# Packed weights, stacking copies on another queue, and a new order of the gate chain in a gated normalization kernel

## The diff under test

The weights are laid out on the host in one array with the constants, which one transfer on ScalarE's queue brings, together with the selectors; the sync queue then holds loads and stores only. ScalarE also issues the stacking copies. On TensorE and VectorE the gate chain of batch 0 stands ahead of most of batch 1's statistics in program order.

```diff
+            act.dma_start(con[:, :], packed).then_inc(weights, 16)
+            act.dma_start(sel[:, :, :], selectors).then_inc(selectors_loaded, 16)
             act.wait_ge(cleared, 1)
             nc.scalar.activation(warm[:, :], half_neg[:, 0:1], ACT.Sigmoid)
-            act.wait_ge(weights, 16 * WEIGHT_DMAS)
             mean_squares(0)
+            act.wait_ge(weights, 16)
             gate(0)
             part(0, 0)
+            stack(0, 0)
             part(0, 1)
+            stack(0, 1)
+            stack(0, 2)
...
             part(1, 0)
+            stack(1, 0)
             copy_s(0, CH - 1, 0)
             part(1, 1)
+            stack(1, 1)
+            stack(1, 2)
             add_mean(0, CH - 3, 0)
             add_mean(0, CH - 3, 1)
             copy_s(0, CH - 1, 1)
```

Sync engine (`load_weights()` is removed; it issued 15 small transfers):

```diff
-            for i in range(IN_FLIGHT):
+            for i in range(CH):
                 load(0, i)
-                if i == 1:
-                    sp.dma_start(con[:, :], consts).then_inc(consts_loaded, 16)
-            load_weights()
-            for i in range(IN_FLIGHT, CH):
-                load(0, i)
-            sp.dma_start(sel[:, :, :], selectors).then_inc(selectors_loaded, 16)
-            for i in range(UNTIL_STACK):
-                load(1, i)
-            stack(sp, 0)
-            for i in range(UNTIL_STACK, RING - CH):
+            for i in range(RING - CH):
                 load(1, i)
...
             for i in range(FREED, CH):
-                if i == CH - TURN + 1:
-                    stack(sp, 1)
                 store(0, i)
```

VectorE, then TensorE:

```diff
             means(0)
+            relu(0)
+            weigh(0)
             stats(1, 0, 0)
-            relu(0)
-            stats(1, 0, 1)
-            weigh(0)
-            stats(1, 1, 0)
             rest(0)
             last_part(0)
-            stats(1, 1, 1)
-            stats(1, 2, 0)
+            stats(1, 0, 1)
             out_weights(0)
-            stats(1, 2, 1)
+            for m in range(BLOCKS, BLOCKS + 3):
+                stats(1, *divmod(m, BLOCKS))
             for n in range(PIECES):
                 compress(0, 0, n)
-            stats(1, 3, 0)
+            for m in range(BLOCKS + 3, BLOCKS * (EARLY - 1) + 1):
+                stats(1, *divmod(m, BLOCKS))
```

```diff
-            pe.wait_ge(consts_loaded, 16)
+            pe.wait_ge(weights, 16)
             for i in range(CH):
                 for n in range(PIECES):
                     stats(0, i, n)
 
-            pe.wait_ge(weights, 16 * WEIGHT_DMAS)
             pe.wait_ge(prepared, 1)
             pe.wait_ge(ones_set, 1)
             group_sums(0)
+            squeeze(0)
+            excite(0)
+            whole(0)
             for n in range(PIECES):
                 stats(1, 0, n)
-            squeeze(0)
-            stats(1, 1, 0)
-            excite(0)
-            stats(1, 1, 1)
-            whole(0)
+            spread_rstd(0)
             for n in range(PIECES):
-                stats(1, 2, n)
-            spread_rstd(0)
-            stats(1, 3, 0)
+                stats(1, 1, n)
 
             pe.wait_ge(selectors_loaded, 16)
             for n in range(PIECES):
                 spread_s(0, 0, n)
-            stats(1, 3, 1)
+            for i in range(2, EARLY):
+                for n in range(PIECES):
+                    stats(1, i, n)
             pe.wait_ge(wout_done, WOUT)
```

More of the change, by code:

```diff
@@ L67 @@
 GROUP_C, GROUP_F, FOLD, THR, NEG_THR, ONE = 0, P, 2 * P, 2 * P + C, 2 * P + C + 1, 2 * P + C + 2
-NCONST = ONE + 1
-EARLY_DMAS = 5 + SIDES
-WEIGHT_DMAS = EARLY_DMAS + HALVES * (1 + 2 * BLOCKS)
+W1H = ONE + 1
+W1F = W1H + HALVES * OC
+W2 = W1F + OC
+B1, B2, WFC = W2 + C, W2 + C + 1, W2 + C + 2
+WBASE = WFC + 1
+NPACK = WBASE + BLOCKS * HALVES * C
 def shape_constants():
     p = np.arange(P)
-    consts = np.zeros((P, NCONST), np.float32)
+    consts = np.zeros((P, W1H), np.float32)
     consts[:, GROUP_C:GROUP_C + P] = (p[:, None] // GROUP == p[None, :] // GROUP) / NTOT
@@ L86, in shape_constants, with packed_weights @@
     return consts
+def packed_weights(w1, b1, w2, b2, wf, bf, wf2, bf2):
+    packed = np.zeros((P, NPACK), np.float32)
+    packed[:, 0:W1H] = shape_constants()
+    w1t, wf2t = np.transpose(w1), np.transpose(wf2)
+    for h in range(HALVES):
+        packed[h:P:HALVES, W1H + h * OC:W1H + (h + 1) * OC] = w1t
+    for side in range(SIDES):
+        packed[side * C:(side + 1) * C, W1F:W1F + OC] = w1t
+    packed[0:OC, W2:W2 + C] = np.transpose(w2)
+    packed[0:OC, B1] = b1
+    packed[0:C, B2] = b2
+    packed[0:C, WFC] = wf[0]
+    packed[C, WFC] = bf[0]
+    for k in range(BLOCKS):
+        for h in range(HALVES):
+            row, col = (k * HALVES + h) * KROWS, WBASE + (k * HALVES + h) * C
+            packed[row:row + NTHR, col:col + C] = wf2t
+            packed[row + NTHR, col:col + C] = bf2
+    return packed
 def row_selectors():
@@ L99, in row_selectors, with build @@
     return pick.astype(mybir.dt.np(BF16))
-def build(nc, x, w1t, b1, w2t, b2, wf, bf, wf2t, bf2, consts, selectors, out):
+def build(nc, x, packed, selectors, out):
     with ExitStack() as ctx:
@@ L124, in build @@
         sel = sb("sel", [SK + 1, SROWS, P], BF16)
[L125 to L129, removed]
+        con = sb("con", [P, NPACK])
+        w1h = con[:, W1H:W1F].rearrange("p (h o) -> p h o", h=HALVES)
+        w1f = con[:, W1F:W2]
+        w2 = con[0:OC, W2:W2 + C]
+        wbase = con[:, WBASE:NPACK].rearrange("p (k h c) -> p k h c", k=BLOCKS, h=HALVES)
         wout = sb("wout", [P, B, BLOCKS, C, HALVES])
-        vec = sb("vec", [C + 1, 3])
         masks = [zin[:, :].bitcast(BF16), pair_sum[:, 0].bitcast(BF16)]
-        b1c, b2c, wfc = vec[0:OC, 0:1], vec[0:C, 1:2], vec[0:C + 1, 2:3]
+        b1c, b2c, wfc = con[0:OC, B1:B1 + 1], con[0:C, B2:B2 + 1], con[0:C + 1, WFC:WFC + 1]
         half_neg = sb("half_neg", [P, 2])
@@ L163, in build @@
         ones_set = sem("ones_set")
-        consts_loaded = sem("consts_loaded")
         weights = sem("weights")
@@ L245, in build @@
         LAST = CH - 1
[L247 to L253, removed]
         block = ctx.enter_context(nc.Block())
@@ L302, in store_pieces @@
                                  ring[:, slot(b, i)].rearrange("p k r f -> p k (r f)")[:, :, cols(n)]).then_inc(stored_ends, 16)
[L304 to L320, removed]
-            for i in range(IN_FLIGHT):
-                load(0, i)
-                if i == 1:
-                    sp.dma_start(con[:, :], consts).then_inc(consts_loaded, 16)
-            load_weights()
-            for i in range(IN_FLIGHT, CH):
-                load(0, i)
-            sp.dma_start(sel[:, :, :], selectors).then_inc(selectors_loaded, 16)
-            for i in range(UNTIL_STACK):
-                load(1, i)
-            stack(sp, 0)
-            for i in range(UNTIL_STACK, RING - CH):
+            for i in range(CH):
+                load(0, i)
+            for i in range(RING - CH):
                 load(1, i)
@@ L359, in _ @@
         def _(pool):
-            nc.gpsimd.memset(w1h[:, :, :], 0.0)
-            nc.gpsimd.memset(half_neg[:, :], -0.5)
-            nc.gpsimd.memset(wbase[:, :, :, :], 0.0).then_inc(cleared, 1)
+            nc.gpsimd.memset(half_neg[:, :], -0.5).then_inc(cleared, 1)
             def stats(b, i):
@@ L390, in compress @@
                 nc.gpsimd.tensor_tensor(d, d, mask(i), ALU.mult).then_inc(compared["pool"], 1)
-            pool.wait_ge(consts_loaded, 16)
             pool.wait_ge(cleared, 1)
@@ L420, in part, with stack @@
                 nc.scalar.activation(parts[n], ps_h[:, :], ACT.Copy).then_inc(part_done[n], 1)
+            def stack(b, n):
+                act.wait_ge(part_done[n], b + 1)
+                act.dma_start(stacked[n * QUARTERS * SROWS:(n + 1) * QUARTERS * SROWS, b].rearrange("m c f -> m (c f)"),
+                              parts[n]).then_inc(stack_done, 16)
             def copy_s(b, i, n):
@@ L600, in prepare @@
             def prepare():
-                dve.wait_ge(weights, 16 * WEIGHT_DMAS)
-                nc.vector.tensor_scalar(w1f[:, :], w1f[:, :], 1.0 / T, None, ALU.mult).then_inc(prepared, 1)
+                dve.wait_ge(weights, 16)
+                nc.vector.tensor_scalar(w1f, w1f, 1.0 / T, None, ALU.mult).then_inc(prepared, 1)
             nc.vector.memset(gates[C:C + 1, :], 1.0)
@@ L705, in squeeze @@
                                      start=True, stop=True)
-                nc.tensor.matmul(ps_h[0:OC, 0:F], w1f[:, :], zin[:, 0:F], start=True, stop=True).then_inc(squeezed, 1)
+                nc.tensor.matmul(ps_h[0:OC, 0:F], w1f, zin[:, 0:F], start=True, stop=True).then_inc(squeezed, 1)
             def excite(b):
                 pe.wait_ge(hidden_done, b + 1)
-                nc.tensor.matmul(ps_h[0:C, :], w2[:, :], hidden, start=True, stop=True).then_inc(excited, 1)
+                nc.tensor.matmul(ps_h[0:C, :], w2, hidden, start=True, stop=True).then_inc(excited, 1)
             def whole(b):
@@ L809 @@
     shared = {
```

(11 more changed lines are left out.)

## The computation

```python
# x: (16, 64, 256, 256) f32; v = _gn(x) normalizes groups of 2 channels over (2, 256, 256)
def _se_branch(z, w1, b1, w2, b2):
    h = jnp.einsum('bcl,oc->bol', z, w1) + b1[None, :, None]
    h = jax.nn.relu(h)
    h = jnp.einsum('bol,co->bcl', h, w2) + b2[None, :, None]
    return jax.nn.sigmoid(h)
zt = _se_branch(jnp.mean(feature_in, axis=2), w1, b1, w2, b2)
zf = _se_branch(jnp.mean(feature_in, axis=3), w1, b1, w2, b2)
out = zf[:, :, :, None] * zt[:, :, None, :]
out = jnp.einsum('bctf,oc->botf', out, wf) + bf[None, :, None, None]
dcomp = jnp.where(out > THRESHOLDS[None, :, None, None], out, 0.0)   # 23 thresholds
out = jnp.einsum('bktf,ck->bctf', dcomp, wf2) + bf2[None, :, None, None]
return out * feature_in          # feature_in is _gn(x); the layer returns x + this
```

## Baseline

| | before |
|---|---|
| time, median of 3 | 261.49 us (261.02 to 263.24) |
| span of the profiled execution, slowest core | 256.4 us |
| busy: TensorE, VectorE, ScalarE, GpSimd | 199.4, 213.1, 127.0, 61.6 us |
| chain that ended last | TensorE 32%, DMA 29%, VectorE 21%, sync queue 8% |
| sync queue, weight issues | 5.18 to 18.93 us, one after another |
| VectorE idle before relu of batch 0 | 3.55 us, released by the squeeze |
| DMA share and rate, 77 to 89 us | 0.25, 88 GB/s |
| landing of a 1 MB load, median | 12.4 us |
| span per core | 250.2 to 256.4 us |

### One profiled run, no edit

How to read it: one execution, slowest core, us unless ns; L and a number is a source line. 1 busy time by engine, 2 the same in 40 slices (tenths; PEclk the granted TensorE clock), 3 DMA queues, 4 the chain that set the end, 5 groups by cost and what they waited for, 6 DMA issues and landing times.

```text
span 256.4 us, 2287 instructions; the slowest of 8 cores (250.2 to 256.4 us)
## 1 busy us (share of the span) xinstructions
PE 199.4 (78%) x744; PEld 88.6 (35%) x744; DVE 213.1 (83%) x277; ACT 127.0 (50%) x171; POOL 61.6 (24%) x46
## 2 busy tenths in 40 slices
PE   0086765676459698878859788989989999999991
PEld 0053332343324243223213233444434444444440
DVE  6374567776636879999999999988989999999992
ACT  2000000000001138667656658856998888888873
POOL 0000000000000508977758698230210000000000
PEclk9999599979959869999997979999999999999998
DMA  6986999999992396669999989622776677676688
GB/s 137 273 275 167 303 303 331 318 336 340 285 341 98 119 343 257 248 189 295 291 360 267 367 277 368 247 113 93 263 293 273 259 286 283 241 295 273 245 319 311
DMA packets 20040, 68.46 MB, mean 267 GB/s; under 512 B 1883, under 2 KB 2779, under 8 KB 20028
## 3 DMA queue, kind: packets, MB, share of 16 engines
q1 hardware_dynamic: 20028, 68.31, 77.1%
HBM read 33.96 MB, written 33.55 MB: 263 GB/s over the span
## 4 chain that ended last, share of the span: by engine, by line
PE 32%; DMA 29%; DVE 21%; SPq 8%; ACT 3%; issue 3%; POOL 2%; POOLq 0%; ACTq 0%; DVEq 0%
PE ps_w L744 24%; DMA ring<-x 24%; DVE ring L597 9%; DVE bn L508 8%; DMA out<-ring 4%; PE ps_s L732 3%; PE ps_f L687 3%; DVE dcomp L581 3%; SPq L275 2%; ACT ring L453 1%; SPq L319 1%; DMA stacked<-gates 1%; POOL pair_sum L374 1%; SPq L318 1%; POOL pair_sum L377 1%
## 5 line engine op out<-in xcount | busy, mean ns | idle before, releaser
L744 PE MATMUL ps_w<-dcomp,wout 128*128 128x512 f32 x256 | 125.5, 615 | 5.4 <-DVE ring L597 4.7
L508 DVE BATCH_NORM_STATS2 bn<-ring 128x6 f32<-128x512 f32 x128 | 81.1, 688 | 23.3 <-DMA ring<-x 23.3
L453 ACT ACTIVATE ring<-ring,mean 128x1024 f32<-128x1024 f32 x63 | 72.1, 1148 | 30.5 <-DVE ring L597 30.5
L597 DVE SCALAR_TENSOR_TENSOR ring<-ring,mean,ps_w 128x1024 f32<-128x1024 f32 x63 | 80.1, 1273 | 3.1 <-PE ps_w L744 3.0
L744 PEld LDWEIGHTS ps_w<-dcomp,wout 128*128 128x128 f32 x256 | 49.1, 196 | 58.2 <-issue 54.8
L687 PE MATMUL ps_w<-ring,con 128*64 128x256 f32 x256 | 37.5, 451 | 29.7 <-DMA ring<-x 16.2
L581 DVE SCALAR_TENSOR_TENSOR dcomp<-dcomp,con 128x512 f32<-128x512 f32 x49 | 43.7, 896 | 1.2 <-ACT dcomp L436 1.2
L436 ACT ACTIVATE dcomp<-ps_s 128x512 f32<-128x512 f32 x64 | 37.1, 583 | 6.3 <-PE ps_s L732 6.3
L687 PEld LDWEIGHTS ps_w<-ring,con 128*64 128x64 f32 x256 | 20.6, 162 | 46.1 <-DMA ring<-x 20.5
L410 ACT ACTIVATE square<-bn 128x128 bf16<-128x128 f32 x2 | 0.7, 371 | 66.3 <-DVE bn L508 66.3
L374 POOL TENSOR_TENSOR pair_sum<-ring 128x1024 f32<-128x1024 f32 x11 | 25.9, 2352 | 19.5 <-DMA ring<-x 19.5
(11 more groups left out here) (50 smaller groups left out, 55.2 us busy)
## 6 DMA issues: line engine op xcount, KB each, us to landing
ring<-x SPq DMA_DIRECT2D x30, 1024.0 KB, 12.4
out<-ring SPq DMA_DIRECT2D x29, 1024.0 KB, 4.3
out<-ring SPq DMA_DIRECT2D x5, 512.0 KB, 3.2
ring<-x SPq DMA_DIRECT2D x4, 512.0 KB, 10.7
stacked<-zin SPq DMA_DIRECT2D x4, 128.0 KB, 3.1
out<-ring SPq DMA_DIRECT2D x2, 256.0 KB, 3.2
stacked<-gates SPq DMA_DIRECT2D x2, 128.0 KB, 3.1
sel<-selectors SPq DMA_DIRECT2D x1, 194.0 KB
```

Source lines behind the costliest of these rows:

```text
L453: nc.scalar.activation(xs, xs, ACT.Identity, bias=mean[:, b, 0:1]).then_inc(out_ready, 1)
L508: last = nc.vector.bn_stats(bn[:, row:row + 2].rearrange("p r m -> p (r m)"), ring[:, slot(b, i), k, 2 * j:2 * j + 2].rearrange("p r f -> ...
L597: nc.vector.scalar_tensor_tensor(out=xs, in0=xs, scalar=mean[:, b, 0:1], in1=ps_w[:, n], op0=ALU.subtract, op1=ALU.mult).then_inc(scaled, 1)
L744: last = nc.tensor.matmul(ps_w[:, n, k], wout[:, b, k].rearrange("p c h -> p (c h)"), dcomp[:, q % DEPTH, :], start=True, stop=True)
```

## Forecast, written ahead of the run

Batch 0's statistics wait for loads, then VectorE is nearly full to 180 us, then TensorE sets the pace. Terms -3.5 - 5.5 + 2 + 1.5 = -5.5 us gave 256.0 us, range 251.5 to 260.5.

## Measured

Run time went up by 2.8%.

The changed kernel takes 267.69 us (265.55 to 268.50, 4 runs) against 261.25 us before: ratio 1.0284, 95% interval 1.0232 to 1.0336. It is slower by 2.8%. Times in this document are medians of all runs and ratios are those of fast runs alone, so a ratio can differ from the quotient of two times (267.69 / 261.25 is 1.025).

A forecast was written before the change was run, and what follows sets the result against it.

The forecast's parts named there:

- strongest counter-case: Stacking copies queue behind four loads in flight, taking 12.4 us instead of 3.0; whole gain eaten, about 263 us.
- Loads issued without gaps: From 19 to 26 us, loads run at 322 instead of 163 GB/s without the small weight transfers: saves 3.5 us.
- Squeeze first in the gate chain: On TensorE, batch 0's squeeze ahead of batch 1's sums starts about 5.5 us sooner; sums between later steps hide in waits.
- Stacking copies beside loads: Last stacking copy, 3.01 us with DMA engines mostly idle, now has loads continuing around it: estimated 2 us more.
- The turn: ScalarE waits for VectorE's last part and issues two copies before the next mean additions: costs 1.5 us before the TensorE-bound stretch.

## Looking back

### Why the prediction was wrong

The prediction was 256.0 us, faster, in a range of 251.5 to 260.5 us. The measured time is 267.69 us, slower than the 261.25 us before, above the range and above the 263 us of its strongest counter-case.

**The main cause.** The stacking copies of batch 0, three small transfers within SBUF that the first output waits for, now run beside 1 MB loads. Before the change the sync queue issued five loads of batch 1, then the copies, then the rest, so the last copy met nearly idle DMA engines (share 0.27 in that stretch, the copy included) and landed in 3.01 us. Freed from that order it took 9.36 us on the profiled core, 8.3 to 9.8 us on all 8 cores. With only these copies moved to ScalarE's queue and the pause gone, the kernel before rose from 259.95 to 266.29 us; with only the loads held back until the copies had landed, the changed kernel fell from 267.69 to 259.35 us, and its copies landed in 2.8 to 2.9 us from the same ScalarE queue. The Trainium skill says on the page "DMA: Bandwidth & Descriptors", section "Issuing engines are not separate DMA queues", that DMAs of all issuing engines run on the same 16 DMA engines and interleave. The trace agrees: while the last copy was in flight, 432 packets of the copies' queue moved in the same stretch as 434 of the loads' queue, and another queue gave the copies no priority (9.36 against 3.01 us).

Point by point:

- *Loads issued without gaps, forecast -3.5 us.* The forecast came from rows of the profiled core, and there it fits: VectorE's total over batch 0's statistics started at 63.60 us instead of 67.29. On the core that came last it went from 67.72 to 65.80 us, 1.9 sooner, and on three of the eight cores it came later (by 0.5 to 2.9 us). With the new order in both, the kernel with packed weights, batch 0's copies on ScalarE and loads paused until they landed takes 255.90 us and the one with the old weights and queue 259.54, 3.6 us apart; but there that total starts only 1.4 us sooner in the median over the cores (65.09 against 66.49), and the last copy, 2.95 against 5.4 us, makes up 2.4 us. So 3.5 us was too much for this term, and that 3.6 comes so near it is luck.
- *Squeeze first in the gate chain, forecast -5.5 us.* This step failed. The start moved, by 9.2 us together with the loads on the profiled core (77.12 to 67.87) and by 6.7 us in the median over the cores (75.05 to 68.38), and this half of the step held. But it was forecast that the sums between the later steps hide in waits, and the gain didn't survive. They had kept TensorE's clock up: alone in the chain, squeeze, excite and product of gates took 1.04 + 0.87 + 1.98 + 2.09 = 5.98 us at granted clock 0.50, instead of 0.68 + 0.43 + 1.01 + 1.15 = 3.27 us. And moved behind the first spread of the gates, 32 of them stood in front of the first output, 5.89 us in the changed kernel against 1.90 us for 8 before; with these 32 put ahead of the spread again, the changed kernel took 264.87 us. With the new order as the only edit, the kernel before took 259.54 us against 259.95: a gain of nothing, with the last copy slower too (5.4 us on the median core against 2.95).
- *Stacking copies beside loads, forecast +2 us.* This term failed most: the right mechanism at less than a third of its size. The last copy cost 9.36 - 3.01 = 6.35 us more, and holding the loads back won 8.3 us of the kernel's time. The counter-case named the same copies, put them at 12.4 us, longer than they took, and still came out at 263 us, because it left the other terms standing.
- *The turn, forecast +1.5 us.* This is where batch 0's last pieces meet batch 1's gates. Right in mechanism, too small. ScalarE works in its program order, so waiting for VectorE's last part and issuing two copies delayed everything behind, and TensorE waited 2.18 us instead of 0.67 for the last thresholded piece. With batch 1's copies back on the sync queue the changed kernel took 264.62 us, 3.1 us less; with the loads paused in both it was 259.35 - 255.90 = 3.4 us. The wait itself is 1.5 us of this. Part of the rest is TensorE's clock behind it, 0.72 from 192 to 198 us instead of 1.00 in the same stage before.

From the squeeze to the first scaled piece the median core took 28.3 us instead of 15.6: 2.5 us more up to the issue of the last copy, 6.4 more for the copy, and 4.1 more behind its landing (medians of the parts, which need not add up exactly). The 6.7 us by which the squeeze starts sooner did not pay for that.

The sum, by the runs: packed weights and longer pause -3.6, order -0.4, unprotected copies +8.3, turn +3.1 gives +7.4 us. The medians of the two kernels differ by 6.4 us (267.69 - 261.25), and the ratio 1.0284 is worth 7.4. What the copies cost depends on the rest (6.3 us in the kernel before, 8.3 us in the changed one), and the first and third term share the pause, so the last microsecond is not resolved. The packed weights alone were not run.

### What to carry to other kernels

A small transfer that a serial chain waits for is worth a pause in the bulk loads around it. Such a pause can be hidden in a queue's order, as here, and go unnoticed when the transfer is moved to another queue. Ask first what the early loads buy: here a full ring stopped them at 2 GB/s until the first store, so the pause had cost nothing. And work that "hides in waits" of a chain has to be placed in the wait that is long enough, not behind the wait's end: an engine that runs its program in order makes everything after a blocked instruction late, be it a matmul or a DMA issue on a compute engine. Last, one core's rows can flatter a term: take the start and end of a stage from all cores.

### What the runs showed of the hardware

- The same copy of 128 KB within SBUF landed in 3.01 us at a DMA share of 0.27 and in 9.36 us beside 1 MB loads, in a stretch with a share of 0.70 and 216 GB/s. With hardly any load beside it, it took the same from either queue: 2.9 to 3.0 us on every core, issued by the sync engine in the kernel before or by ScalarE in the changed kernel with the loads paused.
- A short idle of TensorE can cost more than itself. In the three profiled kernels where ScalarE issues batch 1's copies (24 cores), TensorE waited 2.17 or 2.18 us at the turn, and on 10 of these cores the four matmuls behind the wait took 2.46 to 3.64 us instead of 1.98. In the five others (40 cores) the wait was 0.63 to 0.74 us and the four took 1.98 to 1.99 us on every core.
- In the gate chain the granted clock was 0.50 with the small matmuls alone and 0.94 with sums in between. On the page "TensorE: Matmul & The Clock Gate", section "What's actually happening", the Trainium skill says that "the default state is throttled, and activity releases the throttle"; the trace agrees with these two figures.
